# Maxima over the partitions by TensorE instead of by POOL, in the first stage of a two-layer graph kernel

**Trace summary.** How to read it: one execution, slowest core, us unless ns; L and a number is a source line. 1 busy time by engine, 2 the same in 40 slices (tenths; PEclk the granted TensorE clock), 3 DMA queues, 4 the chain that set the end, 5 groups by cost and what they waited for, 6 DMA issues and landing times.

```text
span 2099.8 us, 29323 instructions
## 1 busy us (share of the span) xinstructions
PE 2058.1 (98%) x11272; PEld 1121.5 (53%) x11272; DVE 1451.3 (69%) x2128; ACT 862.4 (41%) x1082; POOL 145.0 (7%) x107
## 2 busy tenths in 40 slices
PE   8897999999999999999999999999999999999999
PEld 4444444444444444444444444444444468888888
DVE  3784667887788778778877787788775764444443
ACT  3694445445545544554455445545543420000000
POOL 0231000000000000000000000000000101111110
PEclk9998999999999999999999999999999999999999
DMA  6675755755664665466546645664566545455541
GB/s 205 227 252 172 187 130 138 205 133 147 167 181 135 154 172 163 135 165 183 146 134 171 190 130 148 169 178 135 155 165 169 152 91 131 120 127 136 135 122 41
DMA packets 545330, 325.25 MB, mean 155 GB/s; under 512 B 472832, under 2 KB 472832, under 8 KB 541184
## 3 DMA queue, kind: packets, MB, share of 16 engines
q1 hardware_dynamic: 545280, 324.59, 57.0%
HBM read 139.99 MB, written 67.11 MB: 99 GB/s over the span
## 4 chain that ended last, share of the span: by engine, by line
PE 91%; ACT 3%; DMA 2%; issue 2%; DVE 1%; POOL 0%; SPq 0%; ACTq 0%; POOLq 0%
PE ps L791 32%; PE ps L802 31%; PE ps L878 19%; PE ps L855 4%; PE ps L782 3%; DMA work_region<-in_L_gnn_value_dram 1%; PE ps L668 1%; PE ps L675 1%; ACT work_region L978 1%; DMA work_region<-work_region 1%; ACT work_region L944 0%; PE ps L748 0%; ACT work_region L1017 0%; ACT work_region L983 0%; POOL work_region L615 0%
## 5 line engine op out<-in xcount | busy, mean ns | idle before, releaser
L802 PE MATMUL ps<-key_region,work_region 128*128 128x512 f16 x3072 | 671.9, 380 | 0.5 <-DMA work_region<-q_scr 0.5
L791 PE MATMUL ps<-value_region,work_region 128*128 128x512 f16 x3072 | 669.8, 380 | 2.6 <-DMA work_region<-work_region 2.6
L791 PEld LDWEIGHTS ps<-value_region,work_region 128*128 128x128 f16 x3072 | 300.7, 98 | 366.8 <-issue 5.6
L802 PEld LDWEIGHTS ps<-key_region,work_region 128*128 128x128 f16 x3072 | 301.0, 98 | 363.8 <-issue 1.9
L1393 DVE SCALAR_TENSOR_TENSOR work_region<-ps,r_s,work_region 128x512 f32<-128x512 f32 x256 | 190.7, 750 | 161.7 <-PE ps L802 149.0
L1046 ACT ACTIVATE work_region<-work_region 128x1024 f32<-128x1024 f32 x128 | 134.8, 1053 | 349.3 <-DVE work_region L1360 349.3
L1564 DVE SCALAR_TENSOR_TENSOR work_region<-ps,sc,work_region 128x256 f32<-128x256 f32 (+3 forms) x112 | 84.1, 750 | 225.8 <-PE ps L878 225.7
L1366 DVE TENSOR_TENSOR work_region<-work_region 128x1024 f16<-128x1024 f32 x128 | 156.2, 1222 | 77.0 <-ACT work_region L1064 76.9
L878 PE MATMUL ps<-key_region,work_region 128*128 128x256 f16 x1792 | 198.2, 273 | 0.0
L878 PEld LDWEIGHTS ps<-key_region,work_region 128*128 128x128 bf16 x1792 | 175.3, 98 | 20.3
L1052 ACT ACTIVATE work_region<-work_region,nbias,sc 128x1024 f32<-128x1024 f32 x128 | 158.4, 1238 | 51.0 <-DVE nbias L1386 51.0
(11 more groups left out here) (149 smaller groups left out, 1466.4 us busy)
## 6 DMA issues: line engine op xcount, KB each, us to landing
work_region<-in_adj_dram SPq DMA_DIRECT2D x32, 2048.0 KB, 8.5
adj_scr<-work_region SPq DMA_DIRECT2D x128, 256.0 KB, 2.6
work_region<-in_L_gnn_value_dram SPq DMA_DIRECT2D x12, 1024.0 KB, 8.6
work_region<-in_x_dram SPq DMA_DIRECT2D x8, 1024.0 KB, 7.7
value_region<-in_L_gnn_key_dram SPq DMA_DIRECT2D x8, 1024.0 KB, 10.2
q_scr<-work_region SPq DMA_DIRECT2D x8, 1024.0 KB, 5.3
work_region<-q_scr SPq DMA_DIRECT2D x32, 256.0 KB, 8.0
work_region<-in_x_dram SPq DMA_DIRECT2D x32, 256.0 KB, 3.9
```

Source lines behind the costliest of these rows:

```text
L791: last = pe.matmul(bank(6 + b), pT[m][:, lh * (SC // P) + k, :], VV[:, (SC // P) * m + k, rh, :], start=(m == 0 and k == 0 and i == 0), st ...
L802: last = pe.matmul(bank(n % 4), qT[s[1]][:, lh, a, :], KT[:, rh, a, n * D:(n + 1) * D], start=(i == 0), stop=(i == 3 * DB - 1))
```

**Timings so far.**

- time, median of 3: 2099.15 us (2098.99 to 2099.2)
- the profiled execution: 2101.72 us, span 2099.8 us
- PE busy: 2058.1 us (98%)
- DVE busy: 1451.3 us (69%)
- ACT busy: 862.4 us (41%)
- POOL busy: 145.0 us (7%)
- mean granted PE clock: 0.992

**Computes.**

```python
# x (4096, 512), adj (4096, 4096) 0/1 as float32, weights 512 x 512
h = jnp.maximum(_layernorm(x, axis=-1), 0.0)
q = h @ Wq.T + bq;  k = key @ Wk.T + bk;  v = value @ Wv.T + bv
scores = jnp.einsum('nd,md->nm', q, k) / q.shape[0] ** 0.5
adj_scores = scores * adj
adj_scores = jnp.where(jnp.abs(adj_scores) < 1e-05, -1000000000.0, adj_scores)
x = x + (jnp.einsum('nm,md->nd', softmax(adj_scores), v) @ Wm.T + bm)
h = jnp.maximum(_layernorm(x, axis=-1), 0.0)
x = x + (adj @ (h @ weight) + bias)
```

**Change tried.** The three calls of `partition_all_reduce` of the first stage go. In place of each, PE turns the columns of partial maxima into rows of bank 7, DVE takes the maximum along each row, writes it as a small diagonal matrix, PE multiplies that by a matrix of ones, so that every partition has it, and DVE copies it out of bank 7. The second reduction is put into the query products of group 2, the third into those of group 6; the fourth one of the kernel (`w1`, later) stays on POOL.

```diff
+        mt, md = view(R, 75, 1, F32)[:, 0:1], view(R, 75, 1, F32)[:, 1:3]
...
@@ gpsimd
-            pool.wait_ge(maxima_made, 1)
-            pool.partition_all_reduce(gmx[:, 0:2], mx[:, 0:2], P, RMAX).then_inc(maxima_shared, 1)
...
-            lower_queries(0)
-            pool.wait_ge(w2_scanned, 1)
-            pool.partition_all_reduce(gmx[:, 4:5], mx[:, 4:5], P, RMAX).then_inc(maxima_shared, 1)
-            for k in range(1, NG):
-                if k == NG - 2:
-                    pool.wait_ge(maxima_made, 2)
-                    pool.partition_all_reduce(gmx[:, 2:4], mx[:, 2:4], P, RMAX).then_inc(maxima_shared, 1)
+            for k in range(NG):
                 lower_queries(k)
...
@@ tensor
+            def turn_maxima(n, first, last):
+
+                pe.wait_ge(maxima_made, n)
+                pe.transpose(bank(7)[0:last - first, 0:P], mx[:, first:last], ident32[:]).then_inc(maxima_turned, 1)
+
+            def share_maxima(n, first, last):
+
+                pe.wait_ge(maxima_spread, n)
+                pe.matmul(bank(7)[:, 0:last - first], ones[0:last - first, :], md[0:last - first, 0:last - first],
+                          start=True, stop=True).then_inc(maxima_shared, 1)
+            turn_maxima(1, 0, 2)
             for d in range(DB):
                 weight_item(product(lambda a: wv_s[:, a, d * P:(d + 1) * P], lambda a: wmT[:, a, :]))
+                if d == 0:
+                    share_maxima(1, 0, 2)
...
+            SHARED_AT = {2: (2, 4, 5), NG - 2: (3, 2, 4)}
...
+                if k in SHARED_AT:
+                    pe.wait_ge(q32_made, DB * k)
+                    turn_maxima(*SHARED_AT[k])
                 for o in range(DB):
+                    if o == DB - 2 and k in SHARED_AT:
+                        share_maxima(*SHARED_AT[k])
                     if k:
                         pe.wait_ge(q32_made, DB * k + o - 3)
+                    if o == DB - 1 and k in (0, *SHARED_AT):
+                        pe.wait_ge(maxima_copied, SHARED_AT[k][0] if k else 1)
...
@@ scalar
             act.wait_ge(scales_made, 2)
-            act.wait_ge(weight_lo, 2)
             act.wait_ge(q_product, DB * (NG - 1))
...
@@ vector
+            def spread_maxima(first, last, n):
+
+                k = last - first
+                dve.wait_ge(maxima_turned, n)
+                wch.mark(dve.tensor_reduce(mt[0:k, :], bank(7)[0:k, 0:P], AX_X, ALU.max))
+                wch.settle()
+                dve.tensor_scalar(md[0:k, 0:k], ident32[0:k, 0:k], mt[0:k, 0:1], None, ALU.mult).then_inc(maxima_spread, 1)
+
+            def copy_maxima(first, last, n):
+                dve.wait_ge(maxima_shared, n)
+                dve.tensor_copy(gmx[:, first:last], bank(7)[:, 0:last - first]).then_inc(maxima_copied, 1)
+                dve.wait_ge(maxima_copied, n)
...
-            dve.wait_ge(maxima_shared, 1)
+            spread_maxima(0, 2, 1)
+            copy_maxima(0, 2, 1)
...
             def query_step(k):
                 row_terms(group(k - 1))
                 layernorm(group(k), BASE2)
+                if k == 4:
+                    copy_maxima(4, 5, 2)
+                    powers_below(wch, 4, 5, G_W2)
+                    dve.tensor_copy(fl[:, 7:8], fl[:, 4:5]).then_inc(w2_scaled, 1)
                 if k >= 2:
                     lower_h(group(k - 1))
                 norm_scales(group(k))
...
             for k in range(1, NG):
                 query_step(k)
+                if k == 3:
+                    spread_maxima(4, 5, 2)
...
-                if k == 4:
-                    dve.wait_ge(maxima_shared, 2)
-                    powers_below(wch, 4, 5, G_W2)
-                    dve.tensor_copy(fl[:, 7:8], fl[:, 4:5]).then_inc(w2_scaled, 1)
...
             dve.tensor_reduce(mx[:, 2:4], kmx[:], AX_X, ALU.max).then_inc(maxima_made, 1)
             row_terms(group(NG - 1))
+            spread_maxima(2, 4, 3)
             dve.wait_ge(weight_hi, 2)
             dve.scalar_tensor_tensor(w2hl[:, :, 1, :], w232, col(G_W2), w2hl[:, :, 0, :], ALU.mult, ALU.subtract).then_inc(weight_lo, 1)
+            copy_maxima(2, 4, 3)
             lower_h(group(NG - 1))
-            dve.wait_ge(maxima_shared, 3)
             powers_below(own, 2, 4, G_K)
```

More of the change, by code:

```diff
@@ L225, in program @@
         maxima_made, maxima_shared, dve_own, scales_made = sem("maxima_made"), sem("maxima_shared"), sem("dve_own"), sem("scales_made")
+        maxima_turned, maxima_spread, maxima_copied, w1_shared = [sem(n) for n in (
+            "maxima_turned", "maxima_spread", "maxima_copied", "w1_shared")]
         weight_hi, weight_lo, rs_made = sem("weight_hi"), sem("weight_lo"), sem("rs_made")
-        w2_scanned, w2_scaled, w1_scanned, w1_scaled, w1_hi, w1_lo, dve_weights = [sem(n) for n in (
-            "w2_scanned", "w2_scaled", "w1_scanned", "w1_scaled", "w1_hi", "w1_lo", "dve_weights")]
+        w2_scaled, w1_scanned, w1_scaled, w1_hi, w1_lo, dve_weights = [sem(n) for n in (
+            "w2_scaled", "w1_scanned", "w1_scaled", "w1_hi", "w1_lo", "dve_weights")]
         x_loaded = [sem(f"x_loaded{b}") for b in range(2)]
@@ L633, in _ @@
             pool.wait_ge(w1_scanned, 1)
-            pool.partition_all_reduce(gmx[:, 5:6], mx[:, 5:6], P, RMAX).then_inc(maxima_shared, 1)
+            pool.partition_all_reduce(gmx[:, 5:6], mx[:, 5:6], P, RMAX).then_inc(w1_shared, 1)
             add_bias(NT - 1)
@@ L1240, in lower_h @@
                                              hT[g[1]][:, 0, :, s * P:(s + 1) * P], ALU.max, ALU.subtract).then_inc(h_lo, 1)
+            def spread_maxima(first, last, n):
[8 more added lines that the diff above has]
+                dve.wait_ge(maxima_copied, n)
+            wch = Chain(dve, dve_weights)
+            dve.wait_ge(ident_made, 1)
             layernorm((0, 0), own.base + own.k)
@@ L1278, in query_step @@
                 scans(k)
-            wch = Chain(dve, dve_weights)
             for k in range(1, NG):
                 query_step(k)
+                if k == 3:
+                    spread_maxima(4, 5, 2)
                 if k == 2:
@@ L1285, in _ @@
                     wch.mark(dve.tensor_tensor(b2_b[:], b2_b[:], bm_b, ALU.add))
-                    dve.tensor_reduce(mx[:, 4:5], w232, AX_XY, ALU.max, apply_absolute_value=True).then_inc(w2_scanned, 1)
-                if k == 4:
-                    dve.wait_ge(maxima_shared, 2)
-                    powers_below(wch, 4, 5, G_W2)
-                    dve.tensor_copy(fl[:, 7:8], fl[:, 4:5]).then_inc(w2_scaled, 1)
+                    dve.tensor_reduce(mx[:, 4:5], w232, AX_XY, ALU.max, apply_absolute_value=True).then_inc(maxima_made, 1)
             own.rebase(BASE2 + PER2 * NG)
@@ L1506, in attention_step @@
                     lower_h2(NT - 2)
-                    dve.wait_ge(maxima_shared, 4)
+                    dve.wait_ge(w1_shared, 1)
                     powers_below(wch, 5, 6, G_W1)
```

**Outcome.** New time over old: 0.9963, so close to no change.

| | before | after |
|---|---|---|
| time, median of 7 runs each | 2099.20 us (2098.93 to 2102.42) | 2093.15 us (2091.03 to 2094.66) |
| span of the profiled execution | 2099.8 us | 2089.2 us |
| PE busy | 2058.1 us | 2053.7 us |
| POOL busy | 145.0 us | 143.0 us |

The ratio of the times is 0.9963, with a 95% interval of 0.9953 to 0.9973: the kernel is faster by 6.05 us by the medians and by 7.8 us by the ratio (0.0037 x 2099). The profiled execution of after is the fastest of its seven, so the two spans differ by more than the medians do.

What follows compares the result with a forecast made beforehand. First stage: ACT and PE nearly level, both held up by POOL's reductions; the rest bound by PE. Gaps gain about 11 us, new waits cost 3.5: about -8 us, so 2091 us, between 2085.5 and 2096.5.

Steps and rivals of the forecast that it cites:

- The first reduction, during the weight products, makes no difference: First reduction, during the weight products: PE works in one unbroken piece over it, so no change in time was expected.
- PE's two waits for evictions: First stage: PE was said to wait for ACT's query evictions only 4.8 us the first time and 2.2 us the second.
- 3 us of backlog: Second gap: some 3 us of ACT's backlog behind PE's remaining products of the last two groups, counted as gained.
- The first gap: POOL's absence for the second reduction, 77.10 to 93.76 us: taking it off POOL was to gain 5 to 7 us.
- The second gap: POOL's absence for the third reduction, 153.47 to 169.64 us: about 2.2 us plus some 3 us was to be gained.
- The new waits: PE sees all four evictions before turning maxima, 1 to 1.5 us twice; group 4 norm scales come some 1 us later.

**Why the prediction was right, and where two errors cancelled in it.**

**The forecast time, 2091 us, and the gain of 8 us: right in size.** Measured were 2093.15 us, 6.05 us less than before by the medians, 7.8 us by the ratio of 0.9963. The main cause is that POOL no longer leaves its subtractions twice for a reduction, which held up ACT's evictions of the query products for 7.29 and 14.59 us, and through them PE. With the second reduction alone moved to PE the kernel took 2096.23 us, with the third alone 2094.15 us, where the kernel before took 2099.89 us: 3.7 and 5.7 us by the medians, 4.8 and 5.9 us by the ratios. That the total came out so near to the forecast is in part luck, as the steps show.

**"The first reduction, during the weight products, makes no difference": wrong, and the largest miss.** With the first reduction alone on PE the kernel took 2103.64 us, 3.7 us more than before; with it alone back on POOL the changed kernel took 2088.39 us, ratio 0.9945 against 0.9963. The forecast looked at PE, which works through the weight products without a break there, and not at what ACT does meanwhile. ACT waits for the scale before it evicts the later weight products, makes the high half of the weight and normalises the next rows. POOL had served this call at once: its result was used 0.55 us after the maxima, and POOL had stood idle for 31.2 us before the call and had nothing to do for 35.4 us behind it. The way by PE takes four handoffs and stood behind a weight product of 3.6 us, so the scale came 7.3 us after the maxima, not 2.3 us. ACT stood 6.12 and then 5.28 us, and PE waited 3.8 us for it, not 0.7 us. With the product with ones put directly behind the turning the scale came after 4.6 us, PE's wait fell back to 0.7 us, and the time was 2090.16 us.

**PE's two waits for evictions, read as 4.8 us in the first gap and 2.2 us in the second: the wrong way round.** PE's rows of the kernel before have 2.24 us in the first gap (until 95.85 us) and 4.78 us in the second (until 171.73 us). It did little harm to the sum, which is luck: in the first gap PE waited another 4.18 us for ACT's normalising, of which the forecast said nothing, so that 6.4 us stood against its 5 to 7; in the second the 4.78 us stood against its 2.2 us and 3 us of backlog.

**The first gap, 5 to 7 us less some 2 us of new waits: right in size, but what follows the gap was missing.** Across the gap PE gained 3.5 us, with the new waits already in it. Another 2.1 us came behind the gap, up to the turning of the last rows, and the forecast had no term for it. In the kernel before, 0.9 us of it are 16 turnings that took 3.60 us, not 2.68 us, at a granted clock of 0.66 after the wait of 4.18 us; in the kernel with the third reduction alone moved, 2.2 us went with a lower clock behind the same wait. Another 0.55 us is a wait for ACT, which had waited for a load of values. What these loads cost by themselves stays open.

**The second gap, 5.2 less 1.5 us: right in kind, the term of the clock was missing.** PE gained 5.4 us there, from 32.75 to 27.37 us between its turning of the last rows and its last query product. Of this, 2.7 us goes with the clock: after PE's wait of 4.8 us, 24 matmuls had taken 8.00 us at a granted clock of 0.66, and they take 5.3 us at 1.00 when the wait is gone. The forecast counted the wait and the backlog behind it, not the slow matmuls that follow a wait. That PE's clock comes down after it has been idle and goes up again with work is what the Trainium skill describes on the page "TensorE: Matmul & The Clock Gate", section "What's actually happening". The rows of the kernel before agree, with 0.66 after the wait of 4.78 us and 0.66 after that of 4.18 us.

**The new waits, 1 to 1.5 us twice on PE and 1 us in group 4: about right.** PE waited 1.54 us before the turning in group 6, and 0.93 us in group 2. In group 4 ACT waited 2.67 us for the norm scales, more than was put down.

**All in all** the three parts, each alone, change the time by +3.7, -3.7 and -5.7 us, which adds up to -5.7 us; together they change it by 6.05 us. The forecast had 0, about -4 and -4. With the first reduction left on POOL the gain was 11.5 us by the ratio of 0.9945, where the forecast for the two gaps was 8 us: it missed a loss of 3.7 us and a gain of 3.5 us, the latter, by PE's marks, mostly in what the lower clock costs behind a wait. The two cancelled.

**What the gap of POOL was made of.** The reduction itself takes 0.37 us. With two calls in a row in the kernel before, the second began 0.29 us after the first, the gap stayed at 16 us, and the one execution took 2100.17 us. The gap is 6.0 us ahead of the call and 9.7 us behind it, until the first subtraction; in the first gap of the kernel before these were 6.55 and 9.74 us. The Trainium skill, page "GPSIMD Engine Reference", section "2.1 Instruction dispatch", puts the first call of a freshly loaded kernel at about 6 us of code load that no instruction of the profile shows. The 6.03 to 6.55 us ahead of the call agree in size, and a second call that pays nothing fits; that it is a load of code, no run here shows. The Trainium skill, section "4.1 Engine selection" of the same page, gives a reduction over partitions to GpSimd. Here this holds for the first one, and the measurements decide otherwise for the two that stood between other work of POOL.

**What to carry to other kernels.**

Price a call of POOL by what POOL does before and after it: this reduction cost 0.6 us where POOL had nothing else to do, and 16 us of POOL's time between subtractions. So move the calls that interrupt, and leave the one that doesn't: with the first left on POOL the kernel took 2088.39 us, not 2093.15 us. When a result goes over several engines instead, count from the moment its input is made to the moment its user may start, and put every step of it ahead of independent long work in each engine's order.

**What the runs showed that was not expected.**

- The way back from the reduction (9.7 us) costs POOL more than the way to it (6.0 us), and two reductions in a row share one such pair.
- A wait of 4.8 us on PE cost 7.5 us: 4.8 us idle and 2.7 us in the next 24 matmuls. The three other kernels that kept the second gap had it too: waits of 4.4 to 5.0 us, and 7.5 to 8.0 us for the 24 matmuls.
- A wait does not bring the clock down at once every time. After the 3.77 us wait before the first rows of x in the changed kernel, the granted clock from 52 to 57 us was 0.50, the lower level, and 16 turnings took 3.68 us. With the first reduction alone on PE the same turnings came after a wait of 3.78 us and took 1.97 us, at 1.00.
- The same 40 matmuls of the weight products took 17.43 us at a granted clock of 1.00 in one execution, and 20.23 us at a mean of 0.86 in another, with no wait in them. Differences of 2 to 3 us between single executions come from there as well, so the parts above were read from PE's own marks and not from where an execution stood in time. The marks keep the clock's share within them.
